# Routing of each batch moved inside the next batch's last attention, and twelve row buffers for the expert blocks

**Profile.** The page is one execution under the profiler, slowest core; times in us unless marked ns, Lnnn a source line. Parts: engine busy times, 40 slices in busy tenths (PEclk is TensorE's granted clock), DMA queues, the critical chain, the costliest instruction groups (busy, mean ns, idle before and its releaser), DMA issues.

```text
span 792.9 us, 14532 instructions
## 1 busy us (share of the span) xinstructions
PE 602.9 (76%) x4467; PEld 407.1 (51%) x4467; DVE 552.1 (70%) x1709; ACT 369.2 (47%) x739; POOL 319.4 (40%) x337
## 2 busy tenths in 40 slices
PE   4599778878988888888699998798730089888880
PEld 3366533335555555545356666566620067667660
DVE  4879599986667777698976665887652066567654
ACT  1367633222576676755445374344420065455550
POOL 3333231111375666565501023340667434445550
PEclk9899699885799999999899898998755589999995
DMA  5032100000011111101897000000111212122216
GB/s 159 9 92 61 40 21 20 20 20 0 1 44 38 40 30 30 40 22 48 211 274 180 1 2 0 1 1 1 35 41 54 60 49 60 54 61 69 57 34 212
DMA packets 39150, 43.39 MB, mean 55 GB/s; under 512 B 6509, under 2 KB 36855, under 8 KB 39094
## 3 DMA queue, kind: packets, MB, share of 16 engines
q1 hardware_dynamic: 35286, 36.34, 16.8%
q0 software_dynamic: 3776, 6.36, 2.5%
q10 hardware_dynamic: 32, 0.00, 0.0%
HBM read 22.36 MB, written 21.74 MB: 56 GB/s over the span
## 4 chain that ended last, share of the span: by engine, by line
PE 35%; DVE 27%; issue 13%; POOL 10%; DMA 7%; ACT 5%; DVEq 1%; SPq 1%; POOLq 0%; ACTq 0%
POOL sent L524 5%; PE pb L938 4%; PE pb L957 4%; DVE xn L1423 4%; PE pb L868 4%; PE pb L869 3%; PE pb L870 3%; DMA made<-hl,big 3%; DMA big<-sent 3%; DVE o L1922 3%; DVE o L1747 2%; PE pb L948 2%; PE pb L917 2%; DVE big L1961 2%; POOL hl L492 2%
## 5 line engine op out<-in xcount | busy, mean ns | idle before, releaser
L492 POOL TENSOR_TENSOR hl<-big,hh 128x512 f16<-128x512 f32 x72 | 83.5, 1180 | 76.6 <-ACT hh L760 76.6
L868 PE MATMUL pb<-W,hh 128*128 128x128 f16 (+2 forms) x352 | 79.4, 259 | 39.5 <-POOL hl L492 25.5
L549 POOL DMA_INDIRECT made<-hl,big x70 | 68.9, 985 | 80.1 <-ACT hl L805 69.4
L423 POOL TENSOR_TENSOR rstd_x<-var_x,minus_half 128x4 f32<-128x4 f32 x28 | 31.0, 1107 | 167.0 <-DVE var_x L1420 166.9
L869 PE MATMUL pb<-W,hl 128*128 128x128 f16 (+2 forms) x352 | 78.7, 258 | 0.0
L870 PE MATMUL pb<-W,hh 128*128 128x128 f16 (+2 forms) x352 | 78.3, 257 | 0.0
L463 POOL TENSOR_TENSOR W<-stage,W 128x384 f16<-128x384 f32 x56 | 52.2, 935 | 48.1 <-ACT stage L567 48.1
L868 PEld LDWEIGHTS pb<-W,hh 128*128 128x128 f16 x352 | 35.3, 100 | 63.4 <-POOL hl L492 23.2
L1961 DVE SCALAR_TENSOR_TENSOR big<-pb,big 128x512 f32<-128x512 f32 x72 | 46.8, 685 | 27.5 <-ACT big L757 20.1
L760 ACT ACTIVATE hh<-big 128x512 f16<-128x512 f32 x72 | 44.4, 630 | 44.8 <-DVE big L1961 44.8
L868 PE MATMUL pb<-xhl,W 128*128 (+1 forms) x152 | 59.3, 390 | 4.4 <-DVE big L1961 1.6
(11 more groups left out here) (305 smaller groups left out, 1705.8 us busy)
## 6 DMA issues: line engine op xcount, KB each, us to landing
sent<-row SPq DMA_DIRECT2D x12, 1040.0 KB, 16.1
stage<-moe_w SPq DMA_DIRECT2D x56, 192.0 KB, 2.4
big<-sent SPq DMA_DIRECT2D x35, 130.0 KB, 2.1
kbd<-made SPq DMA_DIRECT2D x2, 768.0 KB, 5.3
big<-made SPq DMA_DIRECT2D x2, 768.0 KB, 8.5
made<-hl,big POOLq DMA_INDIRECT x70, 2.2
out<-X SPq DMA_DIRECT2D x4, 256.0 KB, 2.7
X<-x SPq DMA_DIRECT2D x1, 768.0 KB, 9.5
```

What stands on the lines that cost most here:

```text
L492: nc.gpsimd.tensor_tensor(hl[:, j, at + c, :], big[:, j, at + c, :], hh[:, j, at + c, :], ALU.subtract).then_inc(s["split"], 1)
L549: nc.gpsimd.indirect_dma_start(made, bass.IndirectOffsetOnAxis(blk_id[j % ROW_RING][:, half, :], 0), y3[j % Y_RING][:, half, :], None, bou ...
L868: mm(dst, sh, mh, start=start, stop=False)
```

**Timings so far.**

| what | value |
|---|---|
| median of three runs | 793.32 us (784.83 to 796.9) |
| the profiled execution | 794.68 us, span 792.9 us |
| busy, share of the span | TensorE 76%, VectorE 70%, ScalarE 47%, GpSimd 40% |
| last attention with the routing, to the last write of `sent` | about 508 to 626.5 us of the span |
| expert blocks | about 631 to 770 us |
| reading back, adding, storing | about 770 us to the end |

**Computes.**

```python
def _L3_xattn_ref(q, k, v, w_q, b_q, w_k, b_k, w_v, b_v, w_o, b_o):
    qh = _split_heads(q @ w_q.T + b_q)          # 16 heads of 8
    kh = _split_heads(k @ w_k.T + b_k)
    vh = _split_heads(v @ w_v.T + b_v)
    scores = jnp.einsum('bhqd,bhkd->bhqk', qh, kh) / np.sqrt(D_K)
    attn = jax.nn.softmax(scores, axis=-1)
    out = jnp.einsum('bhqk,bhkd->bhqd', attn, vh)
    out = out.transpose(0, 2, 1, 3).reshape(B, S, H * Dk)
    return out @ w_o.T + b_o

def _L3_ffn_ref(x, Wg, Wup, bup, Wdown, bdown):   # E = 12, K = 3, H = 512
    gate_logits = jnp.einsum('bsd,de->bse', x, Wg)
    topw, sel = jax.lax.top_k(gate_logits, K)
    topw = jax.nn.softmax(topw.astype(jnp.float32), axis=-1).astype(x.dtype)
    cw = jnp.einsum('bsk,bske->bse', topw, jax.nn.one_hot(sel, E, dtype=x.dtype))
    h = jax.nn.gelu(jnp.einsum('bsd,edh->ebsh', x, Wup) + bup[:, None, None, :], approximate=False)
    y = jnp.einsum('ebsh,ehd->ebsd', h, Wdown) + bdown[:, None, None, :]
    return jnp.einsum('bse,ebsd->bsd', cw, y)

x = x + _L3_xattn_ref(_layernorm(x), ctx_1024, ctx_1024, ...)
x = x + _L3_ffn_ref(_layernorm(x), ...)
```

**Modification.** Three things change. The layer norm, the normalised rows, the logits, the choice of experts, the count and the place of batch b-1 now all lie in the body of batch b; what is left behind the attention is the routing of the last batch alone. The turned rows, the logits and the counts go to bank 7 of PSUM, the one of the output product, which is why TensorE waits for the rank of batch b-1 before it begins the output product of batch b; the turned values of the last batch go to bank 6. And the blocks have twelve row buffers in place of six (seven behind the hidden buffers, five in `stage`), so a fetch waits for the results of the block twelve before it. On GpSimd the scaling of the down bias goes ahead of the index rows, and the roots of the later batches' layer norms come after the second write of the batch before.

```diff
@@ -86,7 +86,7 @@
 UNROLL = 12
 WIDE = 2 * P
 BLOCKS = ROWS * K3 // WIDE + E3 - 1
-H_RING, X_RING, Y_RING, ROW_RING = 3, 4, 4, 6
+H_RING, X_RING, Y_RING, ROW_RING = 3, 4, 4, 12
 LN3 = ROOTED
 CONSTS = 14
 EARLY_CUTS = 6 * BATCHES
@@ -236,8 +236,8 @@
         flat = big[:, :, :, :].rearrange("p a b s -> p (a b s)")
         h3 = [a.rearrange("p (c t) -> p c t", t=WIDE) for a in
               (flat[:, 0:1024], flat[:, 1024:2048], kbd[3][:, 0:2, :, :].rearrange("p b h k -> p (b h k)"))]
-        blk = [flat[:, 2048 + i * 2 * WORDS:2048 + (i + 1) * 2 * WORDS].rearrange("p (o w) -> p o w", o=2)
-               for i in range(ROW_RING)]
+        blk = [a[:, i * 2 * WORDS:(i + 1) * 2 * WORDS].rearrange("p (o w) -> p o w", o=2)
+               for a, n in ((flat[:, 2048:4096], 7), (stage[:, :], 5)) for i in range(n)]
         blk16 = [b.bitcast(F16) for b in blk]
         blk_id = [b.bitcast(U32)[:, :, W_ID:W_ID + 1] for b in blk]
         halves = [a[:, 0, 2 * i:2 * i + 2, :].rearrange("p b s -> p (b s)") for a in (hh, hl) for i in range(2)]
@@ -509,6 +509,9 @@
                 root_hidden(b, 0)
                 root_hidden(b, 1)
 
+            pool.wait_ge(A[2]["x"], BATCHES + ROUND0[2])
+            pool.wait_ge(ld["pair"], 32)
+            nc.gpsimd.tensor_tensor(bd_row, bd_row, scale64[0:1, :].to_broadcast([1, E3 * P]), ALU.mult)
             pool.wait_ge(ld["fill"], 16 * (E3 + 1))
             pool.wait_ge(M["x"], BATCHES)
             for q in range(BATCHES):
@@ -527,20 +530,16 @@
 
             steps = [(q, k, t) for q in range(BATCHES) for k in range(K3) for t in range(TILES)]
             roots("a3", 2)
-            pool.wait_ge(A[2]["x"], BATCHES + ROUND0[2])
-            pool.wait_ge(ld["pair"], 32)
-            nc.gpsimd.tensor_tensor(bd_row, bd_row, scale64[0:1, :].to_broadcast([1, E3 * P]), ALU.mult)
             pool.drain()
             nc.gpsimd.tensor_copy(bd2[0:1, :], bd_row)
             pool.drain()
             nc.gpsimd.tensor_tensor(bd_low, bd_row, bd2[0:1, :], ALU.subtract).then_inc(pre["const"], 1)
             root_sent(0)
             roots("a3", 3)
-            root_sent(1)
             for q, k, t in steps:
                 send(q, k, t)
-                if q < 2 and (k, t) == (0, 2):
-                    root_sent(q + 2)
+                if q + 1 < BATCHES and (k, t) == (0, 1):
+                    root_sent(q + 1)
 
             def give(j):
 
@@ -614,13 +613,11 @@
 
                     after = following(f"a{l}", b, left > 0)
                     send = l == 3 and b > 0
-                    if l == 3 and b > 1:
-                        send_turn(b - 2)
                     copy(b, 0)
                     copy(b, 1)
-                    if l == 3 and b > 1:
-                        send_high(b - 2)
                     ex(b, 2)
+                    if send:
+                        send_norm(b - 1)
                     if l == 0:
                         cut_high(2 * b, 0)
                     turned(*after)
@@ -628,24 +625,25 @@
                     if l == 0:
                         cut_high(2 * b, 1)
                     query(*after)
+                    if send:
+                        send_turn(b - 1)
                     copy(b, 2)
                     copy(b, 3)
                     if left:
                         ex(b + 1, 0)
-                    if l == 3 and b > 1:
-                        send_exp(b - 2)
+                    if send:
+                        send_high(b - 1)
+                        send_exp(b - 1)
                     if l == 0:
                         cut_high(2 * b + 1, 0)
                     act.wait_ge(s["oT_mm"], (b + r0) + 1)
-                    A_(oT[:, :], pb[6 if left else 7][:, :], ACT.Copy).then_inc(s["oT"], 1)
+                    A_(oT[:, :], pb[6 if left or l == 3 else 7][:, :], ACT.Copy).then_inc(s["oT"], 1)
                     if l == 0:
                         cut_high(2 * b + 1, 1)
                     if left:
                         ex(b + 1, 1)
                     elif l == 0:
                         route_exp(l, 0)
-                    if send:
-                        send_norm(b - 1)
 
                 if l == 0:
                     key_copy(0)
@@ -681,7 +679,7 @@
 
             def send_turn(q):
                 act.wait_ge(D["turned"], 2 * q + 1)
-                A_(xnT3, pb[6][:, :], ACT.Copy).then_inc(D["normed"], 1)
+                A_(xnT3, pb[7][:, :], ACT.Copy).then_inc(D["normed"], 1)
 
             def send_high(q):
                 act.wait_ge(D["normed"], 3 * q + 1)
@@ -805,9 +803,6 @@
                         A_(y3[j % Y_RING][:, half, :], pb[6 + j % 2][:, half * P:(half + 1) * P], ACT.Identity,
                            scale=blk[j % ROW_RING][:, half, W_WEIGHT:W_WEIGHT + 1]).then_inc(s["y"], 1)
 
-                send_turn(BATCHES - 2)
-                send_high(BATCHES - 2)
-                send_exp(BATCHES - 2)
                 send_norm(BATCHES - 1)
                 send_turn(BATCHES - 1)
                 send_high(BATCHES - 1)
@@ -989,37 +984,35 @@
                     scores(b, 2)
                     turn(b, 1)
                     scores(b, 3)
-                    if l == 3 and b > 1:
-                        pe.wait_ge(D["normed"], 3 * (b - 2) + 2)
                     turn_normal(*after)
-                    if l == 3 and b > 1:
-                        pe.wait_ge(s["normed"], TILES * (b + r0))
-                        send_logits(b - 2)
                     values(b, 0)
                     values(b, 1)
                     first_product(*after)
+                    if send:
+                        send_turn(b - 1)
                     turn(b, 2)
                     turn(b, 3)
                     if left:
                         scores_next(b + 1, 0)
+                    if send:
+                        send_logits(b - 1)
                     values(b, 2)
-                    if l == 3 and b > 1:
-                        pe.wait_ge(s["normed"], TILES * (b + r0) + 2)
-                        send_count(b - 2)
                     values(b, 3)
                     if left:
                         scores_next(b + 1, 1)
-                    if left:
+                    if send:
+                        send_count(b - 1)
+                        pe.wait_ge(D["rank"], b)
+                    if left or l == 3:
                         turn_values(b, 6)
                         output_bias()
-                        turn(b + 1, 0)
+                        if left:
+                            turn(b + 1, 0)
                     else:
                         turn_values(b, 7)
                         pe.wait_ge(s["oT"], (b + r0) + 1)
                         output_bias()
                     project(b)
-                    if send:
-                        send_turn(b - 1)
 
                 if l == 0:
                     keys(0)
@@ -1054,13 +1047,13 @@
             def send_turn(q):
                 pe.wait_ge(D["normed"], 3 * q + 1)
                 for t in range(TILES):
-                    ins = nc.tensor.transpose(pb[6][:, t * P:(t + 1) * P], xn3[:, t, :], ident)
+                    ins = nc.tensor.transpose(pb[7][:, t * P:(t + 1) * P], xn3[:, t, :], ident)
                 ins.then_inc(D["turned"], 1)
 
             def send_logits(q):
                 pe.wait_ge(D["normed"], 3 * q + 2)
                 for t in range(TILES):
-                    ins = mm(pb[4][:, 256 + t * E3:256 + (t + 1) * E3], xnT3[:, t * P:(t + 1) * P],
+                    ins = mm(pb[7][:, t * E3:(t + 1) * E3], xnT3[:, t * P:(t + 1) * P],
                              wr[:, E0 + E1:E0 + E1 + E3], start=True, stop=True)
                 ins.then_inc(D["turned"], 1)
 
@@ -1068,7 +1061,7 @@
 
                 pe.wait_ge(D["mask"], q + 1)
                 for t in range(TILES):
-                    dst = pb[5][:, 256 + t * E3:256 + (t + 1) * E3]
+                    dst = pb[7][:, t * E3:(t + 1) * E3]
                     mm(dst, tri16[:, :], mask3[:, t, :], start=True, stop=False)
                     for earlier in range(t):
                         mm(dst, ones16[:, :], mask3[:, earlier, :], start=False, stop=False)
@@ -1272,11 +1265,8 @@
                                  start=True, stop=True)
                     ins.then_inc(D["counted"], 1)
 
-                send_logits(BATCHES - 2)
-                send_count(BATCHES - 2)
                 send_turn(BATCHES - 1)
                 send_logits(BATCHES - 1)
-                pe.wait_ge(D["rank"], BATCHES - 1)
                 send_count(BATCHES - 1)
                 total()
                 table_row()
@@ -1487,44 +1477,53 @@
                         elif l == 0:
                             prep("f0", 1, *steps)
 
-                    send, route = l == 3 and b > 0, l == 3 and b > 1
+                    send = l == 3 and b > 0
+                    if send:
+                        send_ln(b - 1, *range(5))
                     softmax(b, 2, lambda: ln(0))
```

(42 more changed lines are left out.)

**Forecast.** It took GpSimd's 48 indirect writes and TensorE's 16.1 us of waits for fetched row blocks to bound the kernel. Gains of 15 us (routing) and 12 us (buffers) sum to 27 off 793.3: 766 us, range 757 to 777.

**Effect.** The kernel now needs 3.3% less time.

The kernel with the change takes 762.19 us, median of four runs (761.27 to 765.3), against 790.29 us for the kernel before (784.83 to 796.9, four runs, one more than in the table above): ratio 0.967, 95% interval 0.960 to 0.975. Leaving out runs more than 1.5% above the fastest of the same kernel, which count as a slower state, the kernel before took 787.25 us here, so that the gain is 25.1 and not 28.1 us, and 791.0 us beside the experiments, whose gains are taken against that. The profiled execution took 761.63 us, with a span of 759.8 us.

The account below looks back on a forecast made before the run.

Parts of the forecast that it names:

- 15 us for the routing: Routed rows' writes in the last layer: the last 12 end at 611 us instead of 625.5, gaining 15 us.
- 12 us for the buffers: Expert blocks: of TensorE's 16.1 us waiting for row blocks fetched from DRAM, twelve buffers save 12 us.
- the mechanism at the buffers: Expert blocks: with twelve buffers a fetch is free six blocks sooner, so most of the 16.1 us wait goes.
- the start of the row of writes: GpSimd's 48 indirect writes: the first batch is placed at about 542 us, 15 us earlier, so they can start then.
- how long a batch takes with the routing inside: Last layer's attention: additions to X about 19, 20 and 18 us apart, the last at about 581 us, 5 later.
- what ends the writes: GpSimd no longer saturated: last batch placed at about 595.5 us, 14.5 after its addition; its 12 writes end at 611.
- The way to the other side: Shared bank and in-order engines lengthen three batches to 25 us; blocks give 3 us: 791 us, within 2%, chance 0.06.

**Why the prediction was right, and where its two terms were off.**

The forecast was 766 us, and it took 762. The sum, 27 us, was near the measured gain of 25 to 28 us, but it was made of 15 us for the routing and 12 us for the buffers. The routing gave 8.2 us in the trace (8.4 us in time with the routing moved alone), the buffers 20.4 us (17.4 us in time with the twelve buffers alone). One term was too large and the other too small by about as much. Both parts worked in the direction that was told, but that the sum came out so close is luck.

**The main cause.** A fetch into a row buffer waited for the results of the block six before it, and TensorE stood still for 16.1 us in that. With twelve buffers alone the kernel took 773.59 us against 791.0 us, and the 35 blocks took 117.7 us in place of 138.1 us. With seven they took 117.5 us. What held the blocks was the latency of one loop, 7.5 us from scaling a result to turning the rows fetched into its buffer, against just over two periods of 3.2 us. The routing gave the smaller part: its last write started 112.9 us after the start of the stage in place of 121.1 us.

**Right: the mechanism at the buffers. Wrong: its size.** The prediction took 12 of the 16.1 us of waiting, since the waits at the first blocks would stay and some idle time would pass to ScalarE and VectorE. The idle time was nearly right: 1.0 us of waits at the first blocks stayed, 1.2 us passed to waits for the other two engines, and in all TensorE was idle 16.7 us before and 3.2 us after, 13.5 us less. What the prediction put at nothing is the other 6.9 us of the 20.4, in which TensorE was busy with the same work (121.4 us before, 114.6 us after). Most of that is its clock. The granted clock fell from 1.00 to 0.72 in two 6 us stretches of the kernel before, after waits of 2.15 and 1.92 us, and stayed at 1.00 in the blocks of the kernel after. A mean of 0.72 over 6 us is 3.4 us at the lower of the two levels (1.2 and 2.4 GHz), which costs 1.7 us of work, so 3.4 us for both. And it rose to the upper level 7.3 us after the first turn before and 4.8 us after it with the change, another 1.2 us. The 4.6 us are an estimate from those rows; the remaining 2 us were not traced, and may lie in the modelled ends of the matmuls, by which busy and idle time are told apart. The late rise does not belong to the buffers: with six buffers and the routing moved, the clock also rose after 4.8 us and fell once only, and the block stage took 136.2 us with the same 16.1 us of waits. So some 1.9 of the 20.4 us are how the clock happened to fall in one trace. The Trainium skill, "TensorE: Matmul & The Clock Gate", Part 1, says that the gate passes half or all of the clock's pulses by how busy the engine has lately been. The traces agree: 0.50 throughout the pause ahead of the blocks, 1.00 in the blocks of the kernel after, once they were fed.

**Right by luck: the start of the row of writes.** The first batch was expected to be placed at about 542 us, 15 us sooner than before, and its first write began at 542.7 us. But the trace began its attention 4.0 us sooner, at a higher clock and for no reason of the change. Counted from the start of the attention, the first write came 10.4 us sooner. The row of 48 writes then took 2.2 us longer than before (70.6 us from the first to the start of the last, against 68.4), and that leaves the 8.2 us.

**Wrong: how long a batch takes with the routing inside.** The prediction said 19, 20 and 18 us from one addition to X to the next; they took 23.65, 22.4 and 17.6 us. Together that is 6.7 us more than predicted, and the routing's term was 6.8 us too large: this is the step that failed in it. What was missed is an order on ScalarE. The four activations that normalise the rows to be routed (1.63 us) stand ahead of the copy of the next batch's turned rows, TensorE waits 2.46 us for that copy, its clock falls to 0.50 in that wait, its query product takes 2.07 us, and VectorE stands idle 5.9 and 4.6 us for the next batch's first scores. With the normalising moved behind the copy, the kernel took 755.77 us, some 5 us less than a kernel with the order as it is, and the two batches 21.4 and 19.9 us.

**Wrong: what ends the writes.** GpSimd, whose writes followed each other without a pause before, was to have gaps, with the last batch placed at 595.5 us and its 12 writes on the path. The placing came at 597.1 us, and 14.9 us after the last addition, near the estimate of 14.5 us, but GpSimd was then still writing the third batch and came to the last one's rows at 599.2 us. It wrote without a pause from 563.7 us, when the second batch had been placed. The path thus ran through the second batch's late placing, which is why its length mattered: GpSimd stood idle 4.7 us between the first batch's rows and the second's.

**The way to the other side, which did not come: the shared bank.** The prediction's strongest way to the other side had the shared bank and the fixed orders stretch each batch to 25 us. The orders did stretch two of them, to 23.65 us at the most. The bank cost little: TensorE waited 1.9 us before the output product of each of the three batches, a wait that ended with the reading of the counts from the shared bank. But in the third batch that reading began at 559.91 us and took 0.20 us, right behind the last value's normalising at 559.71 us, which the next step on TensorE needs in any case, so at most some 0.2 us of the wait is the bank's. No run had the counts in another bank.

**What to carry to other kernels.**

When an engine waits at a ring of buffers, take the length of the whole loop from the chain of waits, divide it by the period the engine would have without the wait, and compare with the number of blocks between release and use. Here one buffer more was worth as much as six. Short repeated waits of TensorE cost more than their length where they bring the clock down, and removing them gives that back: here 13.5 us of idle time and 6.9 us of faster work. Which of them bring it down, and how often, differed here between two traces of the same block code by some 2 us. Where a second chain is folded into a pipelined body, look on each engine for what now stands in front of the product that feeds the next iteration; that work can wait.

**What the runs showed of the hardware.**

- **A VectorE instruction held by GpSimd.** In the kernel before, the second pair of scale-and-shift instructions of a batch took 0.59 us, the first pair 2.15 us, and the long one ended right behind an instruction of GpSimd that reads two tensors from SBUF, on a single partition, and ran until 522.47 us:

```profile
519.38 3.09 POOL L536 TENSOR_TENSOR m2b<-stage,aw 1x1536 f16<-1x1536 f32 x1
```

```profile
520.67 2.15 DVE L1423 TENSOR_SCALAR xn<-X,mean_x,rstd_x 128x128 f32<-128x128 f32 x2
522.74 0.68 DVE L1461 TENSOR_TENSOR big<-pb,mx 128x512 f32<-128x512 f32 x1
523.34 0.59 DVE L1423 TENSOR_SCALAR xn<-X,mean_x,rstd_x 128x128 f32<-128x128 f32 x2
```

  The kernel before with twelve buffers alone had the same meeting again, begun about 0.3 us earlier in the GpSimd instruction, which ran until 518.75 us there, and the pair took 0.29 us longer:

```profile
515.66 3.09 POOL L536 TENSOR_TENSOR m2b<-stage,aw 1x1536 f16<-1x1536 f32 x1
```

```profile
516.65 2.44 DVE L1423 TENSOR_SCALAR xn<-X,mean_x,rstd_x 128x128 f32<-128x128 f32 x2
```

  After the change that GpSimd instruction ran from 513.03 to 516.12 us, beside VectorE instructions that read PSUM, none of which was longer than elsewhere; both pairs took 0.59 us, and the first batch was 1.3 us shorter. The Trainium skill, "SBUF — State Buffer", section "Who interferes with whom", says that such a VectorE instruction can take the port pair that it shares with GpSimd, and that the later of the two is then blocked until the other has ended. Both meetings agree: in each, VectorE went on only when GpSimd had ended. No run here changed that instruction alone.

- **The clock fell behind some waits of about 2 us and not behind others.** In the blocks with six buffers TensorE's granted clock went to the lower level behind waits of 2.15 and 1.92 us, and during one of 2.72 us in the kernel with the routing moved, and it stayed at the upper level behind one of 2.40 us. In the attention it fell in a wait of 2.46 us, and TensorE's next two matmuls took 2.07 us. With the normalising moved behind the copy it fell during those two matmuls, behind a wait of 0.93 us, and they took 1.30 us. The length of the last wait alone does not tell whether the clock falls.

- **The same code at two clocks.** Three kernels with the same instructions in the attention took 110.3, 112.9 and 112.9 us up to the last write. The granted clock of their second batch was 0.72, 0.94 and 0.50 in three stretches of 6 us in the first, 0.51, 0.78 and 0.57 in the second, and 0.52, 0.78 and 0.56 in the third: the same clocks gave the same time, and other clocks another.
